# Attention states summed with the values as the fixed operand, then transposed; key features ahead of query features

**Profile.** How to read it: one execution, slowest core, us unless ns; L and a number is a source line. 1 busy time by engine, 2 the same in 40 slices (tenths; PEclk the granted TensorE clock), 3 DMA queues, 4 the chain that set the end, 5 groups by cost and what they waited for, 6 DMA issues and landing times.

```text
span 885.8 us, 25494 instructions
## 1 busy us (share of the span) xinstructions
PE 858.6 (97%) x8624; PEld 663.0 (75%) x8624; DVE 650.1 (73%) x1908; ACT 572.1 (65%) x1105; POOL 365.7 (41%) x476
## 2 busy tenths in 40 slices
PE   5999999999998999999999999999998999999997
PEld 3565656566666888888888888888986777777775
DVE  6787888955566766766766767776649888888885
ACT  3666666655456665665555665666545898898885
POOL 5433453800001122322221222222117998898894
PEclk9999999999999999999999999999999999999999
DMA  8000000000005444444444444444410000000000
GB/s 239 19 1 2 1 2 1 13 0 0 0 0 119 98 114 110 123 116 115 120 121 110 102 108 112 105 104 108 119 35 18 25 24 12 24 24 12 24 24 24
DMA packets 50883, 53.73 MB, mean 61 GB/s; under 512 B 12112, under 2 KB 30032, under 8 KB 50832
## 3 DMA queue, kind: packets, MB, share of 16 engines
q1 hardware_dynamic: 49536, 53.04, 23.3%
q10 hardware_dynamic: 1296, 0.01, 0.1%
HBM read 9.52 MB, written 4.69 MB: 16 GB/s over the span
## 4 chain that ended last, share of the span: by engine, by line
PE 89%; DVE 4%; ACT 4%; issue 1%; DMA 1%; POOL 1%; POOLq 0%; DVEq 0%; SPq 0%; ACTq 0%
PE bank L1687 13%; PE bank L1704 7%; PE bank L1463 6%; PE bank L1666 6%; PE bank L1511 6%; PE bank L1416 5%; PE bank L1418 5%; PE bank L1417 5%; PE bank L1644 5%; PE bank L1575 3%; PE bank L1577 3%; PE bank L1576 3%; PE bank L1411 3%; PE bank L1654 2%; PE bank L1455 2%; PE bank L1424 2%
## 5 line engine op out<-in xcount | busy, mean ns | idle before, releaser
L1687 PEld LDWEIGHTS bank<-qf,kf 64*128 64x128 f32 x2048 | 128.0, 187 | 19.9 <-DVE kf L1277 7.8
L1687 PE MATMUL bank<-qf,kf 64*128 64x128 f32 x2048 | 139.5, 278 | 2.7 <-DVE kf L1277 0.4
L615 ACT ACTIVATE qf<-bank 128x512 f32<-128x512 f32 x128 | 69.2, 594 | 38.8 <-PE bank L1644 38.8
L808 POOL TENSOR_TENSOR ez<-two,z 128x32 f32<-128x32 f32 x16 | 93.5, 5842 | 1.3 <-DVE z L1201 0.6
L782 POOL TENSOR_TENSOR var_eps<-mean_var,eps_tile 128x4 f32<-128x4 f32 x48 | 14.9, 311 | 190.5 <-DVE mean_var L986 190.5
L1234 DVE TENSOR_TENSOR aw_odd<-bank,causal 128x512 f32<-128x512 f32 x128 | 79.6, 684 | 5.6 <-PE bank L1687 4.3
L827 POOL TENSOR_TENSOR anTl<-xnT,anTh 128x512 fp32r<-128x512 f32 x14 | 18.0, 1284 | 153.8 <-ACT anTh L663 153.8
L519 ACT CAST qk_stack<-qf 128x512 fp32r<-128x512 f32 x126 | 78.0, 619 | 2.5
L1184 DVE TENSOR_TENSOR qk_stack<-qf,qk_stack 128x512 fp32r<-128x512 f32 x94 | 63.9, 694 | 20.1 <-ACT qk_stack L519 18.8
L841 POOL TENSOR_TENSOR ctxnT<-ctxv,rden 128x512 f32<-128x512 f32 x15 | 19.3, 1285 | 127.1 <-DMA rden<-inverse_sums 127.1
L658 ACT ACTIVATE ctxT<-bank,delta_col 128x512 f32<-128x512 f32 x32 | 22.0, 689 | 75.6 <-PE bank L1711 75.6
(11 more groups left out here) (255 smaller groups left out, 2351.1 us busy)
## 6 DMA issues: line engine op xcount, KB each, us to landing
qk_stack<-qk_high SPq DMA_DIRECT2D x128, 128.0 KB, 2.7
qk_stack<-qk_low SPq DMA_DIRECT2D x128, 128.0 KB, 2.7
ctxv<-ctxT SPq DMA_DIRECT2D x32, 128.0 KB
out_x<-x_all SPq DMA_DIRECT2D x16, 256.0 KB, 2.3
rden<-inverse_sums SPq DMA_DIRECT2D x30, 128.0 KB
x_all<-in_L_attn_x SPq DMA_DIRECT2D x7, 512.0 KB, 7.0
x_all<-in_L_attn_x SPq DMA_DIRECT2D x2, 256.0 KB, 4.8
w_clean<-in_L_ffn_W SPq DMA_DIRECT2D x2, 256.0 KB, 5.0
```

The costliest lines, as they stand in the source:

```text
L615: nc.scalar.activation(to[:, :], src[y][:, :], ACT.Relu).then_inc(feat_ready, 1)
L808: nc.gpsimd.tensor_tensor(ez[:, :, :], two[:, :, :], z[:, :, :], ALU.pow).then_inc(ez_ready, 1)
L1687: last = mm(DIAG_BANK[b][e][:, at:at + P], k[rows, cols], q[rows, cols], start=True, stop=True)
```

**Timings so far.**

| | before |
|---|---|
| time, median of 3 runs | 887.27 us (886.94 to 888.0) |
| the profiled execution's own time | 887.49 us |
| span of the profiled execution | 885.8 us |
| mean granted clock of TensorE, share of full | 0.997 |
| PE busy | 858.6 us (97%) |
| PE weight loads busy | 663.0 us (75%) |
| DVE busy | 650.1 us (73%) |
| ACT busy | 572.1 us (65%) |
| POOL busy | 365.7 us (41%) |
| chain that ended last | PE 89%, DVE 4%, ACT 4%, issue 1%, DMA 1%, POOL 1% |

**Task.**

```python
# 16 heads, D = 8, M = 64 features, chunks of 128 tokens
qp = relu(q_ch @ proj)                      # features of the queries
kp = relu(k_ch @ proj)                      # features of the keys
ctx_hist  = qp @ kv_state                   # what earlier chunks left
norm_hist = qp @ k_state
aw = (qp @ kp.T) * tril
out = (ctx_hist + aw @ v_ch) / (norm_hist + aw.sum(-1) + DELTA)
kv_state += kp.T @ v_ch                     # the states
k_state  += kp.sum(over tokens)
```

**Change tried.** The state sum changes its operands: the values (with their ones columns, 32 columns a head) become the fixed operand, four heads side by side in TensorE's columns, and the keys' features stream past (64 columns). The result has heads in rows, so VectorE copies it to SBUF (`state_rows`), TensorE transposes it (two 128x128 transposes), and ScalarE copies the result to `state`, in one instruction where it took two. `state` gets memory of its own. Apart from that, the features of the keys are made ahead of those of the queries, the keys' evictions come first and wait for two matmuls rather than four, and the two banks that hold the second scores are now those of the keys rather than one of queries and one of keys.

```diff
--- before.py
+++ after.py
@@ -168,7 +168,6 @@
         erec = sb("erec", [P, SUB])
         prob = sb("prob", [P, 2, SUB])
 
-        state = wqk_t[:, :, :].rearrange("p b (j w) -> p b j w", w=VW)
         qf = [sb(f"qf{i}", [P, T]) for i in range(4)]
         kf = [sb(f"kf{i}", [P, T]) for i in range(4)]
         hid, yT = qf[0:4], kf[0:2]
@@ -219,6 +218,8 @@
         rden = sb("rden", [P, T])
         ctxnT = sb("ctxnT", [P, T])
         qf += [sb(f"qf{i}", [P, T]) for i in range(4, 2 * GROUPS)]
+        state = sb("state", [P, NSEQ, HG * VW])
+        state_rows = sb("state_rows", [P, NSEQ, P])
         key_rows = [sb(f"key_rows{o}", [P, 2, NSEQ, 2 * P]) for o in range(SETS)]
 
 
@@ -245,7 +246,7 @@
 
         DIAG_BANK = [[bk[2], bk[3]], [bk[0], bk[1]]]
         KT_BANK = [bk[4], bk[5]]
-        Q_BANK, KEY_BANK = [bk[0], bk[4]], [bk[1], bk[5]]
+        Q_BANK, KEY_BANK = [bk[4], bk[5]], [bk[0], bk[1]]
         JOB_BANK, WOUT_BANK = bk[2], bk[3]
         AW_FREED = (-1, 0, 0, 1)
         PH_BANK = [bk[0], bk[1], bk[2], bk[4]]
@@ -339,9 +340,11 @@
         v_ready = sem("v_ready")
         diag_psum = sem("diag_psum")
         kt_psum = sem("kt_psum")
+        rows_psum = sem("rows_psum")
         state_psum = sem("state_psum")
         diag_ready = sem("diag_ready")
         kt_ready = sem("kt_ready")
+        rows_ready = sem("rows_ready")
         state_ready = sem("state_ready")
         wout_placed = sem("wout_placed")
         bv_ready = sem("bv_ready")
@@ -602,9 +605,9 @@
 
             def features(i, g, first):
 
-                for a, y in ((0, 0), (0, 1), (1, 1)):
+                for a, y in ((1, 1), (0, 0), (0, 1)):
                     src = (Q_BANK, KEY_BANK)[a]
-                    act.wait_ge(feat_psum, 4 * (GROUPS * i + g) + 2 * (a + 1))
+                    act.wait_ge(feat_psum, 4 * (GROUPS * i + g) + 2 * (2 - a))
                     if y == 0 and not first:
                         act.wait_ge(aw_used, SETS * (i - 1) + g // 2 + 1)
                     if a == 1 and not (first and g < 2):
@@ -637,11 +640,8 @@
                 act.wait_ge(state_psum, SETS * i + o + 1)
                 if not (first and o == 0):
                     act.wait_ge(aw_used, SETS * i + o)
-                for e in range(2):
-                    rows, cols = slice(e * M, (e + 1) * M), slice(e * 2 * D, (e + 1) * 2 * D)
-                    nc.scalar.copy(state[rows, :, :, cols].rearrange("p b j w -> p (b j) w"),
-                                   src[rows, 0:NSEQ * HG * VW].rearrange("p (r w) -> p r w", w=VW)[:, :, cols]
-                                   ).then_inc(state_ready, 1)
+                nc.scalar.copy(state[:, :, :], src[:, NSEQ * P:2 * NSEQ * P].rearrange("p (b w) -> p b w", b=NSEQ)
+                               ).then_inc(state_ready, 1)
 
             def qk_high(i, a, src=X_BANK):
                 act.wait_ge(qk_psum, 2 * i + a + 1)
@@ -763,16 +763,14 @@
                 nc.gpsimd.memset(causal[:, :], 1.0).then_inc(late_step, 1)
                 nc.gpsimd.memset(two[:, :, :], 2.0).then_inc(late_step, 1)
                 nc.gpsimd.memset(delta_rows[:, :], 0.0).then_inc(late_step, 1)
-                pool.wait_ge(feat_w_ready, 2)
-                nc.gpsimd.memset(wqk_t[:, :, :], 0.0).then_inc(late_step, 1)
-                pool.wait_ge(late_step, 6)
+                pool.wait_ge(late_step, 5)
                 nc.gpsimd.affine_select(out=causal[:, :], in_=causal[:, :], compare_op=ALU.is_ge, fill=0.0, base=0,
                                         pattern=[[1, P]], channel_multiplier=-1).then_inc(late_step, 1)
                 for v in v_aug:
                     ones = v[:, :, :].rearrange("p s (y w) -> p (s y) w", y=2)[:, :, 0:2 * HG * VW]
                     nc.gpsimd.memset(ones.rearrange("p r (h w) -> p r h w", w=VW)[:, :, :, 1:2 * D:2], 1.0).then_inc(late_step, 1)
                 nc.gpsimd.memset(delta_rows[:, 1:P:2], DELTA).then_inc(late_step, 1)
-                pool.wait_ge(late_step, 10)
+                pool.wait_ge(late_step, 9)
                 nc.gpsimd.memset(var_eps[:, :], 0.0).then_inc(late_ready, 1)
                 pool.wait_ge(late_ready, 1)
 
@@ -1235,6 +1233,13 @@
                                         causal[:, :].unsqueeze(1).unsqueeze(1).to_broadcast([P, 2, 2, P]),
                                         ALU.mult).then_inc(diag_ready, 1)
 
+            def state_rows_kept(i, o, src, first=False):
+                dve.wait_ge(rows_psum, SETS * i + o + 1)
+                if not (first and o == 0):
+                    dve.wait_ge(state_psum, SETS * i + o)
+                V.tensor_copy(state_rows[:, :, :], src[:, 0:NSEQ * P].rearrange("p (b m) -> p b m", b=NSEQ)
+                              ).then_inc(rows_ready, 1)
+
             def sums_inverted(i, first=False):
                 dve.wait_ge(placed, 16 * PLACES * (i + 1))
                 if not first:
@@ -1271,7 +1276,7 @@
 
             def key_features(i, g, first):
 
-                dve.wait_ge(feat_psum, 4 * (GROUPS * i + g + 1))
+                dve.wait_ge(feat_psum, 4 * (GROUPS * i + g) + 2)
                 if not (first and g < 2):
                     dve.wait_ge(diag_psum, 4 * (GROUPS * i + g - 1))
                 V.tensor_scalar(kf[2 * (g % 2)][:, :], KEY_BANK[0][:, :], 0.0, None, ALU.max).then_inc(key_ready, 1)
@@ -1279,6 +1284,10 @@
             def attn_body(i, par, after, first=False, second=False, before_last=False, last=False):
 
                 for g in range(GROUPS):
+                    if g == 0 and not first:
+                        state_rows_kept(i - 1, 1, JOB_BANK)
+                    if g == 2:
+                        state_rows_kept(i, 0, C_BANK, first)
                     if g == 0 and not (first or last):
                         qk_low(i + 1, 0, C_BANK)
                     if g == 2 and not last:
@@ -1289,6 +1298,8 @@
                         key_features(i, g + 1, first)
                     elif not last:
                         key_features(i + 1, 0, False)
+                    if g == 2 and last:
+                        sums_inverted(i - 1)
                     diag_masked(i, g, first)
                     if g == 0 and first:
                         qk_low(i + 1, 0, C_BANK)
@@ -1297,8 +1308,10 @@
                     if g == 2 and not (before_last or last):
                         dve.wait_ge(shift_ready, i + 1)
                         stats(i + NT + 3, after)
-                    if g == 3 and not first:
+                    if g == 3 and not (first or last):
                         sums_inverted(i - 1, second)
+                    if g == 3 and last:
+                        state_rows_kept(i, 1, YTOK_BANK)
             dve.wait_ge(x0_loaded, 16)
             stats(0, 0)
             matrix_magnitude(0)
@@ -1586,6 +1599,7 @@
                     pe.wait_ge(diag_ready, 4 * GROUPS * NT)
                 ffn_hidden(t, 0, odd)
                 if first:
+                    state_transposed(NT - 1, 1, YTOK_BANK)
                     contexts(NT - 1, 1, 1)
                 else:
                     ffn_output(u - 1, 5)
@@ -1638,7 +1652,7 @@
 
             def features(i, g):
                 pe.wait_ge(stacked[g], 16 * COPIES * (i + 1))
-                for a, dst in enumerate((Q_BANK, KEY_BANK)):
+                for a, dst in ((1, KEY_BANK), (0, Q_BANK)):
                     for y in range(2):
                         p, rows = 2 * g + y, slice(y * M, (y + 1) * M)
                         mm(dst[y][:, :], proj_parts[rows, p * P:(p + 1) * P], qk_stack[rows, a, g, :], start=True,
@@ -1660,12 +1674,19 @@
                 pe.wait_ge(v_ready, i + 1)
                 pe.wait_ge(kt_ready, 2 * (SETS * i + o + 1))
                 for b in range(NSEQ):
-                    pairs = v_aug[par][:, 2 * b, :].rearrange("p (e w) -> p e w", e=2)
-                    for j in range(HG):
-                        at, to = (o * HG + j) * VW, (b * HG + j) * VW
-                        last = mm(dst[:, to:to + VW].rearrange("p (e w) -> p e w", e=2),
-                                  key_rows[o][:, j // 2, b, (j % 2) * P:(j % 2 + 1) * P], pairs[:, :, at:at + 2 * D],
-                                  start=True, stop=True)
+                    for e in range(2):
+                        for j in range(HG):
+                            at, to = e * 2 * HG * VW + (o * HG + j) * VW, b * P + e * M
+                            last = mm(dst[j * VW:(j + 1) * VW, to:to + M], v_aug[par][:, 2 * b, at:at + VW],
+                                      key_rows[o][:, j // 2, b, (j % 2) * P + e * M:(j % 2) * P + (e + 1) * M],
+                                      start=True, stop=True, tile_position=(0, j * VW))
+                last.then_inc(rows_psum, 1)
+
+            def state_transposed(i, o, dst):
+
+                pe.wait_ge(rows_ready, SETS * i + o + 1)
+                for b in range(NSEQ):
```

(12 more changed lines are left out.)

**Effect.** The edit cost 1.3% of the run time.

The changed kernel takes 899.4 us (median of 4, 897.3 to 901.1) against 887.6 us: 1.0132 of the time before, 95% interval 1.0116 to 1.0148. Forecast were 867 us.

A forecast was written before the change was run, and what follows sets the result against it. The prediction took TensorE, working almost without a pause in the attention stage, as the bound. From 887.3 us it took 15 us (state sum) and 5 us (net at tile starts and fourth group): 867 us, range 859 to 877.

The forecast's parts named there:

- The state sum: Third group of TensorE's attention tile: 1.87 us, bound by loads, becomes 0.93 us; 0.94 us saved, 15 us over sixteen tiles.
- The rival named: Hand-over from TensorE to VectorE, back, and to ScalarE stalls both halves 1.1 us each: 892 us; chance of slower 0.07.
- the transposes: Two on TensorE, 0.23 us; in the third group they fall into the 0.26 us wait before the scores, costing almost nothing.
- the chain of evictions: At a tile's start, copies on VectorE and ScalarE delay later evictions, giving back the transposes and about 0.6 us more.
- Keys first: Making features of the keys before those of the queries ends the fourth group's 0.22 us wait in each tile.

**Why the prediction was wrong.**

**The main cause of the outcome is code loading at the jump back of TensorE's attention loop.** The change adds 72 instructions a tile to TensorE, 144 to a loop of two tiles, and 108 ahead of the loop. The body grew from 1,570 to 1,714 instructions and moved so that it touches eight blocks of 256 and not seven. At each of five jumps back the body had to be loaded again, nine blocks in each pass: TensorE paused 2.7 to 3.4 us at the jump and 1.0 to 2.0 us at the next block's edge, 23.1 us in all, and worked at 1.2 GHz for some 7 us after each. With the same instructions, the loop's first moved to the start of a block so that the body touches seven, the kernel took 862.7 us and not 899.4 us, the pauses were gone, and the instruction queue moved 33 packets of one block each and not 78. The place alone also slowed the kernel before, by 1.6%, when its loop was moved to touch eight blocks; in the one execution that was profiled the pause was on entering the loop, and the jumps back were free.

The 37 us between the two placings are five times some 7.6 us (a pass of two tiles took 52.7 us against 45.1 us). In the pass that begins at 367.49 us, against tiles of 22.5 us without pauses, the first tile loses 1.5 us to the second pause and 2.0 us while the clock is low and recovering, the second 0.9 us to a longer wait for the key eviction (1.3 us in place of 0.4), and the jump 3.2 us.

**The step that failed** is the one that was not there: the forecast went from TensorE's queue being bound by its loads and matmuls straight to the sum, and took the supply of instructions as free. It cost 37 us. In the trace of before it was free: from 300 to 640 us no matmul waited for issue, and 31 packets brought the whole program of TensorE (8,034 instructions in the compiled program, 31.4 blocks).

The nearest rule is in the Trainium skill, "Runtime: NRT & Kernel Launch", section "Instruction fetch mechanics": TensorE's instruction memory has 128 KiB, 2,048 instructions, and is filled in blocks of 256, and a taken branch out of the window of blocks that are held waits for the fetch of its target. The trace agrees on the block (0.51 MB in 31 packets) and on the wait. This page of the Trainium skill also says that the memory is only two such blocks, fetched in sequence, with no cache to profit from; here a loop of seven blocks ran six passes with 33 packets for the whole program and none of them from the second pass to the loop's end, so for TensorE the measurement says otherwise.

Why eight blocks don't stay is argued and not shown. If the memory holds eight, a body of seven and the block fetched behind it fit, and with a body of eight the block fetched behind it takes the place of the first. That fits the nine packets of a pass and all placings of the changed kernel's loop (0, 1, 3, 5 and 5 jumps of five paused with 0, 22, 72, 103 and 161 instructions in the eighth block), but which block was replaced is in no row. The 2,048 instructions of the Trainium skill's page are eight blocks of 256, by estimate the same.

**The rival named was the wrong one.** The strongest way to a slower time was said to be the hand-over of the states from TensorE to VectorE and back and to ScalarE, stalling TensorE by 1.1 us in each half. With the loop at the start of a block the transposes' loads waited 0.53 us for the rows' copy at the start of a tile, and not at all in the third group of the tiles inside the loop. The time came out slower, but by another way.

**For the work itself the mechanism was right, and so nearly was the sum, in part by luck.** Without pauses the kernel takes 862.7 us, where 867 us were forecast. Two misses offset each other in the third group: the saving was forecast too small, and the transposes were forecast to be free.
- The state sum was forecast at 0.93 us for 32 loads of 32 columns, 29 ns each as in the history product, and 0.94 us saved. The loads took 0.49 us, 15 ns each. The pace went with the streamed columns, not with the loads: four heads side by side came every 56 ns here, where 64 columns are streamed, and every 108 ns in the history product (queries' features by state), where 128 are. From the first state matmul to the next operation it took 1.71 us before (404.86 to 406.57) and 0.59 us without pauses (376.92 to 377.51): 1.12 us saved.
- The transposes take 0.22 us (379.40 to 379.62), as forecast, but fall into no gap. The wait of 0.26 us ahead of the third group's scores was one of the loads, ended by issue and not by an eviction, and the matmuls ran on meanwhile: from the first matmul of the values to the first of the scores it took 2.98 us before (406.57 to 409.55) and 3.20 us without pauses (377.51 to 380.71), the transposes' 0.22 us more. So 1.12 - 0.22 = 0.90 us stayed up to there, where 0.94 us was forecast.
- At the start of a tile, from the first state matmul to the first of the contexts, it took 6.13 us before (369.07 to 375.20) and 5.66 us without pauses (365.66 to 371.32): 0.47 us saved. Less the transposes, the chain of evictions gave back 1.12 - 0.22 - 0.47 = 0.43 us, where 0.6 us was allowed for.
- Keys first was forecast to save 0.22 us a tile; alone it took 888.4 us to 883.4 us, 0.3 us a tile.

**What to carry to other kernels.**

Count the instructions of a loop's body, on the engine that sets the time, as one more limit, and look at the packets of the instruction queue before and after: 31 became 78 here, while the work of the engines fell. A change that adds small instructions can be right by every duration and still lose to the jump back of its loop. When a new pause is said to be ended by "issue", and stands at the start of a loop's body, shift the loop within its block before judging the change; it was worth 37 us of 899.

**What the runs showed of the hardware.**

- TensorE kept a loop of seven blocks of 256 instructions from pass to pass, and at eight it depended on how far the last block was used: 862.7, 873.7, 879.3, 899.4 and 901.1 us for the same instructions with the loop's first at places 0, 100, 150, 181 and 239.
- A jump back that paused brought nine packets of 16 KB in the pass behind it, and one that did not pause brought none: a body that no longer fits is loaded anew as a whole.
- A pause of 3 us costs more than itself: after it the granted clock was 0.50 for some 7 us, and the loss was some 7.6 us a jump, both pauses and all that followed counted.
- Loads of 128x32 fp32, four heads side by side, came every 15 ns (32 in 0.49 us) where 64 columns were streamed, and every 29 ns (16 in 0.46 us) where 128 were.
